# A graph layer's counting stage: the low one-hots built by one pointer compare per tile

### What is the reference?

```python
# x: (3125, 128), src and dst: (100000,), dst sorted
h = segment_sum(x[src], dst, num_segments=3125)      # the first layer's sum over edges
h = (h - mean(h)) * rsqrt(var(h) + 1e-5) * gamma + beta
x = layernorm(x + h @ W.T + b)
# then three layers of relational and attention messages, and layernorm(x + result)
```

### What does the change do?

`lo_t` is kept as f32 (it was f16), so that a column of it can be the scalar pointer of a compare. Each tile's `hot_lo` is then made by its own `tensor_scalar` directly behind the tile's `hot_hi`, in place of one `tensor_tensor` over both tiles with both inputs broadcast. The semaphore is raised by the last of the four.

```diff
--- before.py
+++ after.py
@@ -194,7 +194,7 @@
         x_piece = planes[0:P, 0:3 * HI * D // 2].bitcast(BF16).rearrange("p (c k d) -> p c k d", c=3, k=HI)
         spare0 = 3 * HI * D // 2
         hi_t = planes[:, spare0:spare0 + TILES]
-        lo_t = planes[:, spare0 + TILES:spare0 + TILES + TILES // 2].bitcast(F16)
+        lo_t = planes[:, spare0 + TILES:spare0 + 2 * TILES]
         x_left = h_t[0:P, 0:HI * D]
         counts = [mov[0:P, :, :, :].rearrange("p a t c -> p (a t c)")[:, 0:HI * NB // 2].bitcast(BF16)
                   .rearrange("p (k n) -> p k n", k=HI),
@@ -914,11 +914,12 @@
                             dve.wait_ge(S("counted"), n + 1)
                             slot = g % DEPTH * GT
                             for i in range(GT):
-                                v.tensor_scalar(hot_hi[:, slot + i, :], iota16[:, 0:RW0],
-                                                relkey[:, bass.ds(k * (GB * GT) + (g * GT + i), 1)], None, ALU.is_equal)
-                            v.tensor_tensor(hot_lo[:, slot:slot + GT, :], spread(iota16[:, 0:128], 1, GT),
-                                            spread(lo_t[:, bass.ds(k * (GB * GT) + g * GT, GT)], 2, 128), ALU.is_equal
-                                            ).then_inc(S("hots_set"), 1)
+                                tile = bass.ds(k * (GB * GT) + (g * GT + i), 1)
+                                v.tensor_scalar(hot_hi[:, slot + i, :], iota16[:, 0:RW0], relkey[:, tile], None,
+                                                ALU.is_equal)
+                                ins = v.tensor_scalar(hot_lo[:, slot + i, :], iota16[:, 0:128], lo_t[:, tile], None,
+                                                      ALU.is_equal)
+                            ins.then_inc(S("hots_set"), 1)
 
                     dve.wait_ge(S("block_added"), (j + 1) * BLOCKS + 2)
                     end_round("dense_round", j, True)
```

### What did one profiled run look like?

The page is one execution under the profiler, slowest core; times in us unless marked ns, Lnnn a source line. Parts: engine busy times, 40 slices in busy tenths (PEclk is TensorE's granted clock), DMA queues, the critical chain, the costliest instruction groups (busy, mean ns, idle before and its releaser), DMA issues.

```text
span 3826.6 us, 61909 instructions
## 1 busy us (share of the span) xinstructions
PE 2496.8 (65%) x13358; PEld 1895.8 (50%) x13358; DVE 2270.4 (59%) x8888; ACT 812.6 (21%) x2626; POOL 2589.4 (68%) x2803
## 2 busy tenths in 40 slices
PE   1888556766666666676665666666766666666665
PEld 1454334554555555354554554555355555555553
DVE  4988455555555555556555555555665555555555
ACT  0554231111111111231111111111211111111112
POOL 1466547777777777267777777776477777777772
PEclk9999787878888887787878887878878788878878
DMA  1000012222222222122222222221122222222221
GB/s 56 1 0 0 1 49 52 52 52 53 53 52 52 53 52 53 26 52 52 53 52 52 53 52 52 53 53 47 46 53 53 52 52 53 53 52 53 52 53 45
DMA packets 96706, 176.89 MB, mean 46 GB/s; under 512 B 39554, under 2 KB 56840, under 8 KB 96402
## 3 DMA queue, kind: packets, MB, share of 16 engines
q0 software_dynamic: 75264, 159.11, 16.4%
q1 hardware_dynamic: 21394, 17.29, 1.6%
HBM read 168.06 MB, written 8.19 MB: 46 GB/s over the span
## 4 chain that ended last, share of the span: by engine, by line
POOL 33%; PE 23%; DVE 15%; issue 15%; DMA 5%; DVEq 4%; POOLq 3%; ACT 1%; SPq 1%; ACTq 0%
POOL rows L417 28%; PE banks L457 23%; POOL acc L366 5%; DMA rows<-table,idx 4%; DVE prod L956 2%; DVE mov L995 2%; DVE er_e L965 2%; DVEq L946 2%; DVE acc L820 2%; DVE mov L1000 1%; POOLq L362 1%; DVE score L987 1%; DMA er_b<-in_src 1%; DVE score L988 1%; DVE hit L952 1%
## 5 line engine op out<-in xcount | busy, mean ns | idle before, releaser
L417 POOL DMA_INDIRECT rows<-table,idx x2352 | 2313.1, 983 | 750.7 <-issue 707.4
L457 PE MATMUL banks<-mov,rows 128*128 128x240 f32 x4704 | 1446.2, 468 | 1056.7 <-DVE mov L1000 1054.0
L457 PEld LDWEIGHTS banks<-mov,rows 128*128 128x128 f32 x4704 | 1084.2, 243 | 1346.6 <-ACT agg_flat L1187 1182.1
L995 DVE TENSOR_SCALAR mov<-iota,relkey 128x192 f32<-128x192 f16 x2352 | 643.7, 334 | 4.9
L457 PEld LDWEIGHTS banks<-agg_flat,wrel_sb 128*128 128x128 f32 x2784 | 466.5, 213 | 10.8 <-issue 0.9
L457 PE MATMUL banks<-agg_flat,wrel_sb 128*128 128x168 f32 x2784 | 461.6, 329 | 0.3 <-ACT agg_flat L1187 0.2
L1187 ACT ACTIVATE agg_flat<-banks 128x240 f32<-128x240 f32 x1182 | 396.7, 365 | 282.2 <-PE banks L457 276.6
L1226 ACT ACTIVATE ex<-score 128x16 f32<-128x16 f32 x588 | 127.4, 217 | 1510.1 <-DVE score L990 1510.1
L987 DVE TENSOR_TENSOR score<-rows,er_e 128x16 f32<-128x16 f32 x588 | 111.3, 189 | 536.7 <-DMA rows<-table,idx 525.3
L1000 DVE TENSOR_TENSOR mov<-hit,ex 128x192 f32<-128x192 f32 x588 | 205.1, 349 | 369.8 <-ACT ex L1226 369.8
L820 DVE TENSOR_TENSOR acc<-acc,part 128x36 f32 x1218 | 241.7, 198 | 177.9 <-ACT part L1197 22.5
(11 more groups left out here) (181 smaller groups left out, 1626.3 us busy)
## 6 DMA issues: line engine op xcount, KB each, us to landing
rows<-table,idx POOLq DMA_INDIRECT x2352, 2.5
table<-rows SPq DMA_DIRECT2D x18, 257.8 KB
x_t<-h_t SPq DMA_DIRECT2D x1, 1600.0 KB, 6.9
er_b<-x_t SPq DMA_DIRECT2D x1, 1600.0 KB, 6.8
er_b<-in_x SPq DMA_DIRECT2D x1, 1562.5 KB
out_x<-er_b SPq DMA_DIRECT2D x2, 500.0 KB
out_x<-er_b SPq DMA_DIRECT2D x1, 562.5 KB
er_b<-in_edge_weight SPq DMA_DIRECT2D x1, 390.6 KB
```

What stands on the lines that cost most here:

```text
L417: pool.indirect_dma_start(rows[:, t, 0:width], None, table[:, :], bass.IndirectOffsetOnAxis(ap=idx[:, b, t:t + 1], axis=0)).then_inc(gathe ...
L457: return nc.tensor.matmul(o, a, b, start=start, stop=stop)
L995: v.tensor_scalar(mov[:, t // GT, t % GT, 0:RC], iota16[:, 0:RC], relkey[:, bass.ds(sp_no * TS + t, 1)], None, ALU.is_equal)
```

### How long did it take before?

| What | Value |
|---|---|
| median time | 3847.42 us |
| the profiled execution: time, span | 3828.35 us, 3826.6 us |
| busy over the whole span | TensorE 65%, VectorE 59%, ScalarE 21%, GpSimd 68% |
| VectorE's first and last one-hot | 100.5 us, 420.7 us |
| GpSimd's first and last window add | 146.0 us, 464.8 us |
| VectorE busy in 165 to 185 us, 185 to 205 us | 20.00 us, 12.33 us |
| granted clock in the same two stretches | 1.00, 0.74 |
| a half block's 14 adds start at, while VectorE works | 322.90, 335.15, 346.95 us |
| the chain of waits from 60 to 520 us | GpSimd's add (L366) 45.1%, its register load (POOLq L362) 8.2% |
| TensorE around 250 us: starts of two count matmuls, three feeds, the next two | 249.83, 250.09, 250.52 us |

### What was predicted before the run?

GpSimd's adds were taken to end the counting stage; shut out by VectorE, they would alternate: 255 us of passes, 153 us of adds, about 14 x 1.6 us of register loads, so 3847 + 65 = 3912 us; predicted 3910, range 3818 to 3955.

### Did it help?

The edit saved 1.2% of the run time.

The changed kernel takes 3798.39 us (median of 6, 3796.85 to 3800.97); the kernel before, run beside it, takes 3845.24 us (median of 6, 3824.54 to 3851.41). The ratio is 0.9881, 95% interval 0.9863 to 0.9900: 47 us faster, where 65 us slower was forecast.

A forecast was written before the change was run, and what follows sets the result against it.

The forecast's parts named there:

- what bounds the stage: First layer's counting stage: GpSimd's last add, at 464.8 us, ends it, 44 us after VectorE's last one-hot; VectorE off path.
- which compare lets an add in: VectorE's one-hot passes: GpSimd reaches SBUF only beside the broadcast compare, one add per 0.75 us pass, not beside pointer compares.
- the only gap: The broadcast compare's 0.34 us of each 0.75 us VectorE pass, taken as GpSimd's sole access; the change removes it.
- the 65 us of loss: Counting stage: VectorE and GpSimd take turns, 255 us passes plus 153 us adds, ending near 530 us instead of 465.
- the pointer compare: VectorE's low one-hots: two 128-wide pointer compares at 0.12 us each, pass 0.65 us, saving 39 us off the path.
- The other side: Counting stage: VectorE waits briefly for TensorE each pass, adds go at 0.69 us, long stalls vanish: 3820 us; faster 0.27.
- TensorE's clock: Counting stage: a lower clock after each stop could add some 20 us to the forecast.

### Why was the prediction wrong?

The first layer's counting stage runs VectorE's compares beside GpSimd's window adds, and GpSimd ended the stage. The prediction was 3910 us, range 3818 to 3955, with 0.60 on slower; the kernel went from 3845.24 to 3798.39 us, 47 us faster and below the whole range.

**The main cause.** The broadcast compare, the one `tensor_tensor` that made both tiles' low one-hots, has both inputs in SBUF and kept GpSimd's adds waiting; the pointer compares that replace it have one SBUF tensor input each and let the adds through. Beside VectorE the adds' starts moved from 0.75 to 0.41 us apart, the median add fell from 567 to 224 ns, the longest from 33 us to 0.41, and the stage's last add started at 429.3 us in place of 464.8. The proof is a run that kept the broadcast compare, as long as before, and only read its iota from PSUM: the adds' median fell to 208 ns, none took more than 0.38 us, and the time fell to 0.9886 of the kernel before, the same as the change's 0.9881. The slow pace and the shut-outs are two harms, and the second needs no long compare: with the broadcast compare cut into one of 128 columns per tile, both inputs still in SBUF, the median add took 228 ns, but three took 40 to 49 us, and the kernel took 1.0089 of the time before. The Trainium skill, SBUF — State Buffer, section Who interferes with whom, says that a VectorE instruction with two SBUF inputs contends with a GpSimd instruction that reads SBUF; the trace agrees, 0.57 us against 0.21.

**Right: what bounds the stage.** The prediction said that GpSimd's adds set the stage's end and that VectorE's own cost is not on that path. Before, ScalarE waited 53.1 us for a buffer that GpSimd held; after, nothing. VectorE's pass (the one-hots of two tiles) without adds went from 0.75 to 0.74 us only, and to 0.81 beside them, and the time still fell by 47 us. In the changed kernel GpSimd's adds no longer set the pace: the chain of waits between 60 and 520 us has GpSimd's add at 2.6% in place of 45.1% and the pointer compares at 28%.

**Wrong, and the step that turned the sign: which compare lets an add in.** In the kernel before, an add started 0.08 us ahead of the broadcast compare and ended 0.07 us behind the compare's record:

```profile
211.08 0.57 POOL L366 TENSOR_TENSOR acc<-acc,agg_flat 128x12 f32 x1 [0.18 <-POOL acc L366]
...
211.16 0.42 DVE L919 TENSOR_TENSOR rows<-iota,acc 128x256 bf16<-128x256 f16 x1
```

I read it as an add that gets its turn during the broadcast compare and is kept out by the pointer compares, so that the change would close the only gap. It was an add held by that compare, let go at its end. Its 0.57 us are, to 0.02 us, the 0.21 us of an undisturbed add and 0.34 us, the share of the pass that the compare holds. The same rows allowed both readings, and the 65 us of loss rested on the wrong one: the sum put 153 us of adds behind 255 us of VectorE's passes, one after another, 14 blocks of 28. In the changed kernel 336 of the 392 adds ran beside the pointer compares, at 0.23 us each, and only the last two blocks' 56 came behind VectorE's last one-hot.

**Wrong in size: the pointer compare.** I took 0.12 us for 128 elements and a pass of 0.65 us. It takes 0.16 us, and the pass 0.74 without adds. From 300 to 128 elements only 0.05 us is saved, so most of such a compare doesn't depend on its width, and VectorE, not TensorE, still paced the passes.

**The other side was named, with the wrong mechanism.** I gave 3820 us for adds slipping through while VectorE waits for TensorE, at one per pass. VectorE waited 0.5 us in all, and adds went at two per pass. The long shut-outs did vanish, but I expected that for short waits that never came. TensorE's clock, for which I allowed some 20 us after stops, had no stop to follow: before, the granted clock was 0.74 in two stretches of 20 us with such stops; in the changed kernel it was 1.00, the 2.4 GHz level, in every one from 105 to 405 us.

**What stays open.** Some adds were shut out for many passes (33 and 10 us before; 40 to 49 us with the broadcast compare cut per tile; 45 us in the kernel before with every second add left out) until VectorE stopped. Shorter ones, 4.6 and 1.4 us in the last of these kernels and 2.1 us in the one cut per tile, ended while VectorE ran on. All were in kernels whose low compare had two SBUF inputs. These kernels' times also spread more, 11 to 27 us from fastest to slowest against 4 us for the three kernels without such a compare, so longer shut-outs in other executions may be the rest between the 29 us of the traces and the 47 us of the medians; that is argued, not shown. Why one add is let in after the next compare and another after 49 us no run tells. The stage gained 35.5 us in the two traces and the executions only 29: from the last add's start to the end they took 3361.8 and 3368.3 us. That may not be chance: the changed kernel with half its adds took 3366.4 us there, the three other profiled kernels 3357.8 to 3363.4. In the later layers GpSimd's gathers were busy 8 us longer in the changed kernel (2321.1 against 2313.1 us); what lengthens them isn't shown.

### What carries over to other kernels?

Where GpSimd works out of SBUF beside a dense row of VectorE instructions, look for VectorE instructions with two SBUF tensor inputs: here a pointer compare, or an operand moved to PSUM, freed GpSimd though VectorE gained nothing. When a short instruction of one engine always ends just behind one kind of instruction of another, don't decide from the rhythm which lets it through; set its length with the other engine idle (0.21 us) beside its length there (0.57 us), and see whether the difference is the length of the suspected blocker. Shut-outs are found by the maximum of a group, not by its mean.

### What was not expected of the hardware?

- One GpSimd add of 12 columns can wait for 10 to 49 us behind VectorE instructions of 0.2 to 0.5 us each; all seven adds of this kind ended as soon as VectorE stopped (0.06 to 0.07 us after the record of its last compare).
- The pointer compares hold GpSimd up hardly at all: an add takes 0.23 us beside them, 0.21 alone. It is VectorE that pays, with 0.81 us a pass in place of 0.74. The 172 columns between the widths cost 0.05 us (0.29 ns each); in the broadcast compare, 256 against 128 columns cost 0.34 against 0.20 us (1.1 ns each). The Trainium skill, SBUF — State Buffer, section Who interferes with whom, says that a `tensor_scalar` in a two-port mode contends with GpSimd too, and that whoever is second is blocked for the whole instruction. Here no add in the changed kernel took over 0.41 us, and the runs don't show which mode the compares were in.
- The broadcast compare with its iota in PSUM is not slower than that from SBUF: both keep the pass at 0.75 us, with adds beside it too.
